# Projecting queries, keys and values as three products of high and low parts in a one-core attention layer

## The edit

The weight and the transposed tokens are kept as a high part, rounded to F32R, and a low part, what is left. Queries, keys and values are sums of high x high, low weight x high tokens and high weight x low tokens, each a matmul over the whole array, where the kernel before had full fp32 matmuls on 32-column tiles. ScalarE copies the turned tokens back to x_hat and then rounds them into xt, and GpSimd subtracts to get xt_low. Buffers are shared to make room: attn_t and x2t become spread, y becomes x1.

```diff
-QK = ((-22, (2, 1, 1)), (-19, (1, 1, 1, 1)), (-8, (2, 2)), (-3, (1, 1, 1, 1)))
-V = ((-6, (1, 1, 2)), (2, (2, 2)))
+QK = ((-22, (2, 2, 2)), (-19, (2, 2, 1, 1)), (-8, (3, 3)), (-3, (2, 2, 1, 1)))
+V = ((-6, (2, 2, 2)), (2, (3, 3)))
+PRODUCTS = 6
+XT_HIGH, XT_LOW = (-24, -23), -11
...
-            def project_qk(cc, quarter, bank):
+            def project_qk(cc, product, bank):
                 b, f, s = chunk_of(cc)
-                part, kc = divmod(quarter, KC)
-                if quarter == 0 and cc % 4 == 0:
+                which, kc = divmod(product, KC)
+                if product == 0 and cc % 4 == 0:
                     pe.wait_ge(xt_done, KC * (b + 1))
-                columns = slice(part * C, (part + 1) * C)
-                for q in range(QUARTERS):
-                    col = s * C + f * P + q * QUARTER
-                    ins = pe.matmul(bank[q * QUARTER:(q + 1) * QUARTER, columns], wqkv_t[:, kc, col:col + QUARTER],
-                                    xt[:, kc, columns], start=(kc == 0), stop=(kc == KC - 1), skip_group_check=True)
-                if quarter == 3:
+                if product == KC and cc == 0:
+                    pe.wait_ge(qkv_low, 1)
+                if product == 2 * KC and cc % 4 == 0:
+                    pe.wait_ge(xt_split, b + 1)
+                col = s * C + f * P
+                weight, tokens = (wqkv_t, wqkv_low, wqkv_t)[which], (xt, xt, xt_low)[which]
+                ins = pe.matmul(bank, weight[:, kc, col:col + P], tokens[:, kc, :], start=(product == 0),
+                                stop=(product == PRODUCTS - 1), skip_group_check=True)
+                if product == PRODUCTS - 1:
                     misc_filled(ins, ("qk", cc), raw_done, cc + 1)
+
+            def project_v(b, u, product, bank):
+                part, first = divmod(2 * product, PRODUCTS)
+                tok = (2 * u + part) * P
+                for k in (first, first + 1):
+                    which, kc = divmod(k, KC)
+                    weight, tokens = (wqkv_t, wqkv_low, wqkv_t)[which], (xt, xt, xt_low)[which]
+                    ins = pe.matmul(bank[:, part * C:(part + 1) * C], tokens[:, kc, tok:tok + P],
+                                    weight[:, kc, 2 * C:3 * C], start=(k == 0), stop=(k == PRODUCTS - 1),
+                                    skip_group_check=True)
...
+                        dve.scalar_tensor_tensor(out=dst.rearrange("p (x d i) -> p x d i", i=PAIRS, d=D // 2), in0=src,
+                                                 scalar=SCALE if chunk < 2 else 1.0,
+                                                 in1=high.rearrange("p (x d i) -> p x d i", i=PAIRS, d=D // 2),
+                                                 op0=ALU.mult, op1=ALU.subtract)
...
             def take_mean(b, t):
                 if t == 0:
                     act.wait_ge(x_loaded, 16 * (b + 1))
+                    if b:
+                        act.wait_ge(xt_split, b)
...
-                        copy_turned("xt", b, kc, xt, xt_done)
+                        act.wait_ge(misc_full, full_at["xt", b, kc])
+                        act.activation(x_whole(kc), by_tile(bank_at("xt", b, kc)), ACT.Copy, scale=ROOT_C) \
+                            .then_inc(xt_whole, 1)
+                    b = complete_at(now, XT_HIGH[kc])
+                    if b is not None:
+                        act.wait_ge(xt_whole, KC * b + kc + 1)
+                        act.copy(by_tile(xt[:, kc, :]), x_whole(kc)).then_inc(xt_done, 1)
...
+                b = batch_at(slot, XT_LOW)
+                if b is not None:
+                    pool.wait_ge(xt_done, KC * (b + 1))
+                    for kc in range(KC):
+                        ins = pool.tensor_tensor(by_tile(xt_low[:, kc, :]), x_whole(kc),
+                                                 by_tile(xt[:, kc, :]).bitcast(F32), ALU.subtract)
+                    ins.then_inc(xt_split, 1)
...
-                    pool.tensor_tensor(y[:, :, :], x1[:, :, :], over_tokens(ffn_bias), ALU.add) \
+                    pool.tensor_tensor(x1[:, :, :], x1[:, :, :], over_tokens(ffn_bias), ALU.add) \
...
                 if b:
-                    sp.wait_ge(attn_done, KC * b)
+                    sp.wait_ge(y_done, 2 * b)
```

More of the change, by code:

```diff
@@ L144, in layer @@
         slope8 = sb("slope8", [P, H])
-        wqkv_t = sb("wqkv_t", [P, KC, 3 * C])
+        wqkv_t = sb("wqkv_t", [P, KC, 3 * C], F32R)
+        wqkv_low = sb("wqkv_low", [P, KC, 3 * C], F32R)
         proj_t = sb("proj_t", [P, KC, C])
@@ L156, in layer @@
         x_in = sb("x_in", [P, T, C])
-        x2t = sb("x2t", [P, KC, N])
         minus_mean = sb("minus_mean", [P, 2, T])
@@ L162, in layer @@
         x_hat = sb("x_hat", [P, T, C])
-        y = sb("y", [P, T, C])
-        xt = sb("xt", [P, KC, N])
+        xt = sb("xt", [P, KC, N], F32R)
+        xt_low = sb("xt_low", [P, KC, N], F32R)
         raw = sb("raw", [P, N])
@@ L182, in layer @@
         num = sb("num", [P, KC, N])
-        attn_t = sb("attn_t", [P, KC, N])
         x_res = sb("x_res", [P, T, C])
@@ L222, in layer @@
         first_centred, first_xhat = sem("first_centred"), sem("first_xhat")
-        xt_done = sem("xt_done")
+        xt_whole, xt_done, xt_split = sem("xt_whole"), sem("xt_done"), sem("xt_split")
+        qkv_low = sem("qkv_low")
         raw_done = sem("raw_done")
@@ L283, in layer @@
         k_high = [num[:, f, :] for f in range(2)]
-        k_placed = [attn_t[:, f, :].bitcast(F32R) for f in range(2)]
+        k_placed = [spread[:, f, :].bitcast(F32R) for f in range(2)]
         picked = junk[:, 0, :].bitcast(F32)[:, 0:2 * PAIRS]
@@ L387, in scores_bank, with x_whole, by_tile @@
             return ps_t[:, t, :] if n < T_LAG else ps_s[:, t % 2, :]
+        def x_whole(kc):
+            return x_hat[:, :, kc * P:(kc + 1) * P]
+        def by_tile(row):
+            return row.rearrange("p (t q) -> p t q", t=T)
         def head_at(slot, begin):
@@ new lines, in project_v @@
+            def project_v(b, u, product, bank):
[7 more added lines that the diff above has]
+                                    skip_group_check=True)
+                if product == PRODUCTS - 1:
+                    misc_filled(ins, ("v", b, u), v_staged, 2 * b + u + 1)
@@ L548, in keep_busy @@
                 for _ in range(count):
-                    pe.matmul(ps_s[:, 1, :], ident[:, :], wqkv_t[:, 0, 0:N], start=True, stop=True)
+                    pe.matmul(ps_s[:, 1, :], ident[:, :], wqkv_t[:, 0, 0:N].bitcast(F32), start=True, stop=True)
             turn_weights()
@@ L573, in tensor_program @@
                                 bank = misc_bank("v", b, u)
-                            linear(quarter, bank, "v", b, u, xt, wqkv_t[:, :, 2 * C:3 * C], xt_done, KC * (b + 1),
-                                   v_staged)
+                            project_v(b, u, quarter, bank)
                         b, quarters = due(now, *PROJ[u])
@@ L579, in tensor_program @@
                                 bank = misc_bank("proj", b, u)
-                            linear(quarter, bank, "proj", b, u, attn_t, proj_t, attn_done, KC * (b + 1), x1_done)
+                            linear(quarter, bank, "proj", b, u, spread, proj_t, attn_done, KC * (b + 1), x1_done)
                         b, quarters = due(now, *FFN[u])
@@ L584, in tensor_program @@
                                 bank = misc_bank("ffn", b, u)
-                            linear(quarter, bank, "ffn", b, u, x2t, ffn_t, x2t_done, KC * (b + 1), y_done)
+                            linear(quarter, bank, "ffn", b, u, spread, ffn_t, x2t_done, KC * (b + 1), y_done)
                     for c in range(4):
@@ L594, in tensor_program @@
                         if b is not None:
-                            turn_tokens("xt", b, kc, x_hat, xhat_done, b + 1, xt_done)
+                            turn_tokens("xt", b, kc, x_hat, xhat_done, b + 1, xt_whole)
                             if b == 0:
@@ L615, in proj_part @@
                     tok = t * P + q * QUARTER
-                    ins = pe.matmul(ps_t[q * QUARTER:(q + 1) * QUARTER, t, 0:C], attn_t[:, kc, tok:tok + QUARTER],
+                    ins = pe.matmul(ps_t[q * QUARTER:(q + 1) * QUARTER, t, 0:C], spread[:, kc, tok:tok + QUARTER],
                                     proj_t[:, kc, :], start=(kc == 0), stop=(kc == KC - 1), skip_group_check=True)
@@ L655, in ffn_tile @@
                     tok = t * P + q * QUARTER
-                    ins = pe.matmul(ps_t[q * QUARTER:(q + 1) * QUARTER, t, C:2 * C], x2t[:, kc, tok:tok + QUARTER],
+                    ins = pe.matmul(ps_t[q * QUARTER:(q + 1) * QUARTER, t, C:2 * C], spread[:, kc, tok:tok + QUARTER],
                                     ffn_t[:, kc, :], start=(kc == 0), stop=(kc == KC - 1), skip_group_check=True)
@@ L673, in scale_qkv_weight @@
                 ins.then_inc(qkv_scaled, 1)
+                dve.wait_ge(qkv_scaled, 1)
+                for kc in range(KC):
+                    for chunk in range(4):
```

(43 more changed lines are left out.)

## The program it belongs to

```python
h = layernorm(x)                                    # no weights
q, k, v = split(h @ qkv_w.T)                        # 32 x 16 heads x 512 x 16 each
q, k = rope(q), rope(k)
a = softmax(q @ k.T * 16**-0.5 + alibi)             # full 512 x 512, a penalty before the diagonal
x = x + (a @ v) @ proj_w.T + proj_b
h = layernorm(x)
x = x + h @ W.T + b + (h @ V_r) @ C.T
```

## Where the time went without the edit

| | |
|---|---|
| median of 3 runs | 2073.22 us (2067.47 to 2078.94) |
| profiled execution, its own time | 2063.88 us |
| its span | 2062.6 us |
| TensorE matmul busy | 2011.3 us, 98% |
| VectorE busy | 1891.4 us, 92% |
| ScalarE busy | 1523.3 us, 74% |
| GpSimd busy | 1307.5 us, 63% |
| mean granted TensorE clock | 0.992 |
| chain that ended last | PE 89%, DVE 4%, issue 2% |
| line L441 (queries, keys), instructions | 4096, 309.3 us busy |
| line L454 (values), instructions | 2048, 144.1 us busy |

### Profiler output for the unedited kernel

The page is one execution under the profiler, slowest core; times in us unless marked ns, Lnnn a source line. Parts: engine busy times, 40 slices in busy tenths (PEclk is TensorE's granted clock), DMA queues, the critical chain, the costliest instruction groups (busy, mean ns, idle before and its releaser), DMA issues.

```text
span 2062.6 us, 77965 instructions
## 1 busy us (share of the span) xinstructions
PE 2011.3 (98%) x31552; PEld 1143.4 (55%) x31552; DVE 1891.4 (92%) x5430; ACT 1523.3 (74%) x2548; POOL 1307.5 (63%) x1096
## 2 busy tenths in 40 slices
PE   5999999999999999999999999999999999999997
PEld 2455555555555555555555555555555555555554
DVE  5899999999999999999999999999999999999973
ACT  2477777787777787777777777777877778777663
POOL 5557666667666677766676766676766666766522
PEclk8999999999999999999999999999999999999999
DMA  4443443444343444334444344344344344443421
GB/s 145 118 116 105 118 118 110 120 134 120 111 112 112 123 127 126 109 113 120 110 128 129 106 118 121 106 125 136 101 126 117 108 118 136 111 119 104 109 65 38
DMA packets 177766, 236.55 MB, mean 115 GB/s; under 512 B 30349, under 2 KB 115709, under 8 KB 177405
## 3 DMA queue, kind: packets, MB, share of 16 engines
q1 hardware_dynamic: 164400, 226.33, 39.0%
q10 hardware_dynamic: 13004, 5.23, 1.0%
HBM read 53.48 MB, written 18.86 MB: 35 GB/s over the span
## 4 chain that ended last, share of the span: by engine, by line
PE 89%; DVE 4%; issue 2%; DMA 1%; ACT 1%; POOL 1%; SPq 0%; ACTq 0%; DVEq 0%; POOLq 0%
PE ps_s L477 29%; PE ps_o L500 21%; PE ps_misc L454 17%; PE ps_misc L441 13%; PE ps_misc L428 3%; PE ps_t L487 3%; DVE junk L716 2%; PE ps_misc L510 2%; DVE attn_t L742 1%; DMA at<-halves 1%; PE ps_t L477 0%; ACT pt L979 0%; DMA at<-turned 0%; DVE row_max L716 0%; DVE ps_t L726 0%
## 5 line engine op out<-in xcount | busy, mean ns | idle before, releaser
L716 DVE CUSTOM_DVE_ANT_1 junk<-ps_s,alibi 128x512 bf16<-128x512 f32 x1972 | 1284.0, 688 | 107.5 <-PE ps_s L477 83.7
L979 ACT ACTIVATE pt<-ps_t 128x1024 f32<-128x1024 f32 x1024 | 1048.9, 1025 | 411.1 <-DVE ps_t L726 403.0
L487 PE MATMUL ps_t<-at 64*128 64x512 f32 x2048 | 765.3, 453 | 8.4 <-ACT pt L979 4.3
L477 PE MATMUL ps_s<-at 64*128 64x512 f32 x2004 | 761.8, 457 | 2.9 <-DMA at<-halves 0.9
L500 PE MATMUL ps_o<-pt,v_one 128*17 128x128 f32 x16384 | 638.8, 273 | 0.2
L500 PEld LDWEIGHTS ps_o<-pt,v_one 128*17 128x17 f32 x16384 | 443.6, 98 | 193.5 <-issue 46.0
L726 DVE SCALAR_TENSOR_TENSOR ps_t<-behind,slope,ps_t 128x256 f32<-128x256 f32 x1024 | 492.1, 481 | 15.7 <-PE ps_t L487 15.6
L477 PEld LDWEIGHTS ps_s<-at 64*128 64x128 f32 x2004 | 334.4, 184 | 248.5 <-issue 117.3
L487 PEld LDWEIGHTS ps_t<-at 64*128 64x128 f32 x2048 | 339.4, 184 | 20.3 <-ACT pt L979 12.6
L1148 POOL TENSOR_TENSOR halves<-rope_a,swapped 128x512 fp32r<-128x512 f32 x126 | 159.6, 1288 | 250.8 <-DMA swapped<-rope_b 250.8
L441 PE MATMUL ps_misc<-xt,wqkv_t 128*32 128x256 f32 x4096 | 309.3, 392 | 3.2 <-DVE ps_o L779 1.1
(11 more groups left out here) (116 smaller groups left out, 1705.1 us busy)
## 6 DMA issues: line engine op xcount, KB each, us to landing
at<-halves SPq DMA_DIRECT2D x192, 512.0 KB, 4.0
swapped<-rope_b SPq DMA_DIRECT2D x256, 128.0 KB, 2.5
x_in<-in_L_attn_x_dram SPq DMA_DIRECT2D x32, 512.0 KB, 5.7
num<-o_sb SPq DMA_DIRECT2D x512, 32.0 KB, 2.3
spread<-recip_dram SPq DMA_DIRECT2D x127, 128.0 KB
x_res<-in_L_attn_x_dram SPq DMA_DIRECT2D x31, 512.0 KB, 4.2
out_dram<-y SPq DMA_DIRECT2D x31, 512.0 KB, 3.2
at<-turned SPq DMA_DIRECT2D x60, 64.0 KB
```

What stands on the lines that cost most here:

```text
L477: pe.matmul(scores_bank(n, t), operand(n, 0)[:, t * P:(t + 1) * P], operand(n, 1), start=True, stop=True).then_inc(s_done, 1)
L487: pe.matmul(ps_t[:, j, :], operand(n, 1)[:, j * P:(j + 1) * P], operand(n, 0), start=True, stop=True).then_inc(t_done, 1)
L716: dve.tensor_tensor_reduce(unused, scores_bank(n, t), table, 1.0, LOWEST, ALU.add, ALU.max, row_max[:, hb % 2, t, hh:hh + 1]).then_inc(max ...
L979: act.activation(pt[:, h % 2, 2 * pair:2 * pair + 2, :], ps_t[:, 2 * pair:2 * pair + 2, :], ACT.Exp).then_inc(exp_done, 1)
```

## Timing with the edit

The edit cost 5.0% of the run time.

The changed kernel takes 2176.77 us (2171.2 to 2181.68, four runs) against 2072.02 us for the kernel before (2067.47 to 2078.94, four runs): a ratio of 1.0505, 95% interval 1.0482 to 1.0528. It is slower by 105 us, where 50 us had been forecast. The two profiled executions lie 118 us apart (2063.88 and 2181.68 us), so differences read from their traces are somewhat larger than those of the medians.

The account below looks back on a forecast made before the run. TensorE and VectorE, depending on each other, were taken to set the half-slots. A 2.0 to 2.3 us wait for GpSimd less 0.3 to 1.2 us gained gave likeliest +1.6 us per batch, +50 us over 31: 2123 us, range 2075 to 2160.

Parts of the forecast that it names:

- The wait for GpSimd: First query chunk's third half-slot: TensorE waits for the tokens' low part behind the rotary sums, costing 2.0 to 2.3 us per batch.
- ScalarE's two added copies: ScalarE, each batch: two more copies fall inside TensorE's wait for GpSimd; no separate cost was given.
- strongest counter-case of the forecast: Rotary sums end about 2 us earlier, wait vanishes, 1.2 us per batch gained, 2036 us; faster by over 0.5%: 0.18.
- The matmuls: TensorE's projections: a query or key chunk falls from 1.77 to 1.5 us, values gain nothing; 0.3 to 1.2 us per batch gained.
- Six half-slots with two quarters each: Half-slots with 16 projection instructions, 2.10 us each, lose their 0.33 us excess, 2.0 us per batch before what larger pieces keep.
- The term: TensorE's projections: a 512-column matmul with its load hidden takes an estimated 0.25 us, against 0.33 us for a 64-row one.
- the floor: Half-slots with 8 projection instructions take 1.77 us, about VectorE's time, which is busy 92% of the span.
- Four value matmuls: Value projections: each 256-column matmul costs about 0.145 us; half-slots with four keep 0.05 to 0.1 us of excess.

## Looking back

### Why the forecast had the right sign and half the size

The main cause is GpSimd's added 2.5 us per batch, its subtraction for the low part of the tokens. It holds TensorE up, which computes in order, and thereby the scores and VectorE. (A batch is 32 half-slots of scores, projections and value products. "Old tiles" are the kernel before's fp32 matmuls on 32-column tiles, 32 instructions for a chunk of queries or keys, where the change has six matmuls over the whole array.) With the change's matmuls a batch takes 64.70 us with the subtraction and 62.69 us with neither the subtraction nor the read of its result: 2.0 us of the 3.2 us that a batch lost, about 62 us over 31 batches; the medians of the two kernels, 2176.8 and 2117.5 us, lie 59 us apart. With the old tiles put back the same step is 1.6 us in the traces (61.64 to 63.24) and 62 us in the medians (2078.3 to 2140.4), start included.

**The wait for GpSimd, forecast at 2.0 to 2.3 us per batch: right in place and sign, and in size in part by luck.** The forecast took from one batch that GpSimd's last rotary sums end 0.55 us before TensorE wants the low part, in the third half-slot of the first query chunk, and that the subtraction of 2.5 us comes behind them. Over 29 batches of the kernel before these sums end 0.96 us ahead on average, which leaves a wait of 1.55 us. The two half-slots there went from 3.46 to 5.77 us, and without the read to 3.78 us. Of these 2.0 us about 1.5 us is the wait; TensorE's idle time in front of the two products averages 1.42 us. The other 0.5 us is TensorE's clock: in 10 of 29 batches it was granted half of it after the wait. These took 7.06 us where the others took 5.09 us, and 0.53 us of that difference is a longer wait (1.77 against 1.24 us). The forecast had no term for the clock: its 2.0 us were too much for the wait, and the clock made up for it. ScalarE's two added copies, which it put inside this wait, stand ahead of it: in one batch they start at 1096.11 and 1098.34 us, and the wait is the 0.49 us up to 1104.02 us.

**What it did not see: the delay has more than one way to TensorE.** GpSimd's chain from the rotary sums through the normalisation to the next rotary products has less slack (1.08 us on average in the kernel before) than the subtraction is long (2.5 us). With the old tiles and nobody on TensorE reading the result a batch still took 63.03 us, against 61.64 us without the subtraction, the wait now being in front of the transposes of the maxima. My own expectation of 2080 us for that kernel fell by this: it took 2125 us. The strongest counter-case of the forecast, that the wait vanishes and the time comes to 2036 us, would not have followed: with the subtraction made 2.5 us earlier the kernel took 2147 us, and with the subtraction left out and its result not read, 2117.5 us.

**The matmuls, forecast to give 0.3 to 1.2 us per batch: this is the step that failed.** They cost 1.05 us (62.69 against 61.64 us, neither with the subtraction). Six half-slots with two quarters each were to lose 0.33 us, 2.0 us in all, less what the larger pieces keep; they became 0.3 us shorter together, and the other twelve with such projections 1.4 us longer. The term was 0.25 us for one product of 512 columns, with its weight load hidden. By the distances between starts one product alone holds TensorE 0.42 us, two 0.67 us and three 0.89 to 0.91 us: about 0.24 us for each further one, as estimated, but 0.18 us more for every visit, a run of projection matmuls between work on other tile shapes. The old tiles paid little for a visit (8 instructions 0.46 us, 16 instructions 0.88 us). A chunk in three visits of two is 2.0 us, against 1.8 us for its 32 instructions on column tiles (0.88 and twice 0.46 us). The start-to-start distance of 0.33 us of a score matmul over 512 columns, which the forecast had in its rows and lowered to 0.25 us, was the better number. The second half of the slip is the floor: a half-slot with two products was put at VectorE's 1.77 us, and took 1.90 us. Ten of the 18 half-slots with projections of queries, keys and values are such, and together they account for the loss (1.1 us more per batch than with the old tiles); in eight of them the old schedule had one quarter, which in the first chunk took 1.77 us. Four value matmuls cost 0.67 us, not four times 0.145 us. The new shapes and the new division into half-slots were changed together, and no run separates the two.

The Trainium skill, "TensorE: Matmul & The Clock Gate", section on LDWEIGHTS (loading the stationary operand), puts a load's nanoseconds at its columns divided by 1.2; for 128 columns that is, as an estimate, 107 ns. By that page a load that is not hidden behind a matmul would be, as an estimate, more than half of the 0.18 us of a visit. No run here separates it, and the loads' own records read 187 ns in the median, which is the figure to go by.

**The start, not in the forecast.** It grew by 14.6 us. With old tiles and neither subtraction it still grew by 8.6 us, so by what is left in that kernel the larger part belongs to ScalarE's two further copies ahead of the first projection, the shared buffers and the clock. The granted clock of the first 100 us is 0.86 before, 0.76 in that kernel and 0.61 after, where 20 to 80 us run at 0.50. The subtractions add 3.3 us (87.8 against 84.5 us) and the new matmuls with the read 2.6 us (90.4 against 87.8 us). How the first 8.6 us divide wasn't tried.

**ScalarE's copies within a batch, taken as hidden: right in cost.** With old tiles and no subtraction a batch took 61.64 us against 61.48 us.

Added up for a batch: 0.16 us for ScalarE and the buffers, 1.05 us for the matmuls, about 1.5 us for the wait and 0.5 us for the clock, 3.2 us in all. The forecast had 1.6 us: 2.0 to 2.3 us for the wait less a gain that was a loss. Over 31 batches the matmuls' 1.05 us, where a gain was forecast, are 33 us, and the start, which had no term, is 15 us.

### What to carry to other kernels

An engine that is busy 63% of the span, as GpSimd was, may have little slack in one stretch (here 1.08 us); before work is added to it, follow its queue from the last outside event (here a transfer) to each of its readers, not only to the reader of the new result. A kernel in which the new result is made and not read, beside one in which it is not made, tells the wait from the work. Price a matmul by start-to-start distances in visits as short as the kernel's own: here 0.18 us a visit made six matmuls in three visits slower than the 32 instructions that they replaced.

### What the runs showed of the hardware

A wait of about 2 us on TensorE can cost more than itself. In the stretch shown above TensorE did nothing for 1.66 us, and was then granted half its clock for some microseconds, in which 16 instructions of the value products took 1.06 us instead of 0.63 us. That happened in 10 of 29 waits in the profiled execution of the change, and in 4 of 29 with the old tiles and the wait. The length alone does not decide: the clock was kept after a wait of 2.20 us and lost after one of 1.50 us. What else does is open.

On `ps_misc`, the projections' bank, F32R matmuls of 128 rows and 128 columns follow each other 0.24 us apart over 512 columns of the other operand and 0.12 us apart over 256, when they are inside a run of the same shape. The first and the last of a run cost more: one alone holds TensorE 0.42 us. The old fp32 tiles show hardly any such cost: 8 instructions hold it 0.46 us, 16 hold it 0.88 us.
